# Adding the weighted states of a selective scan in DRAM instead of on VectorE

### What is the reference?

```python
x = x + 0.5 * ffn(layernorm(x))                  # FP4 blocks of 16; 256 -> 704 -> 256
x = x + mixer(layernorm(x))
x = x + 0.5 * ffn(layernorm(x))

def mixer(x):                                    # x: (16, 1024, 256) over the chip
    xp = rmsnorm(x) @ w_in                       # 256 -> 2 * 512
    x_ssm, x_gate = split(xp)
    u = silu(causal_conv4(x_ssm) + conv_b)
    dt_low, B, C = split(u @ w_x)                # 16, 16, 16
    delta = softplus(dt_low @ w_dt + 2 * b_dt)
    A = -exp(A_log)                              # (512, 16)
    for t in range(1024):                        # h: (512, 16)
        h = exp(delta[t, :, None] * A) * h + (delta[t] * u[t])[:, None] * B[t]
        y[t] = sum over n of h[:, n] * C[t, n]
    y = y + u * D
    return (y * silu(x_gate)) @ w_out + x
```

### What does the change do?

y no longer lives in SBUF. For each unit `skip` writes u*D as a first tile of 128 x 2048 floats (1 MB), which a plain DMA stores into a buffer in DRAM. In each step ScalarE scales all four turned tiles into one of two such tiles in SBUF, and GpSimd issues one accumulating DMA of 1 MB that adds it to the buffer; each waits until the one before has landed, and a tile is written again only when the DMA that read it has landed. At the unit's end the sum is read back into SBUF (`y_back`, the space of `conv_in`) for `turn_y`. VectorE's `accumulate`, TensorE's `keep` and its bank go, and that bank becomes the second bank of `turn_h`. The scheduler gets estimates for the new pieces (680 ns for a scaling; 1000 ns for the issue of an add and 7000 ns until it lands). The diff, cut to its core:

```diff
-KEPT = (0,)
-MIX_BANK, TURNED, DECAY_BANKS = 5, (2,), (6, 7)
+MIX_BANK, TURNED, DECAY_BANKS = 5, (2, 4), (6, 7)
+NDEC, NST, NB, NTERM = len(DECAY_BANKS), 3, 3, 2
+TERMS = NS + 1
+term_of = lambda m: m // NS * TERMS + 1 + m % NS
...
+        step("SP", 100, "skip_out", u, after=[("ACT", "skip", u, ND - 1)], lag=4000)
...
+        step("SP", 100, "y_in", u, after=[("POOL", "add_up", NS * (u + 1) - 1)] + [sp(u + 1, 1)] * (u + 1 < NU), lag=5000)
...
-                step(reader(k), 570 if k in KEPT else 663, "accumulate", m, k,
-                     after=[("PE", "turn_h", m, k), ("ACT", "skip", u, ND - 1)] + [("PE", "keep", m - 1, k)] * (k in KEPT))
-                if k in KEPT:
-                    step("PE", 896, "keep", m, k, after=[("ACT", "accumulate", m, k)] + [("DVE", "keep_out", u - 1)] * (n == 0))
-        step("DVE", 660, "keep_out", u, after=[("PE", "keep", NS * (u + 1) - 1, KEPT[-1])])
+                step("ACT", 680, "term", m, k, after=[("PE", "turn_h", m, k), ("ACT", "skip", u, ND - 1)] +
+                     ([("POOL", "add_up", m - NTERM)] if n >= NTERM else [("SP", "skip_out", u)] * n))
+            step("POOL", 1000, "add_up", m, after=[("ACT", "term", m, UK - 1), ("POOL", "add_up", m - 1)] +
+                 [("SP", "skip_out", u)] * (n == 0), lag=7000)
...
-        y = sb("y", [P, 2, UK, DI])
+        terms = sb("terms", [P, NTERM, UK, DI])
-        kept = sb("kept", [P, DI])
+        y_rows = nc.dram_tensor("y_rows", (NU, P, UK * DI), F32, kind="Internal").ap()
+        y_back = conv_in[:, :, 0:UT]
...
+        def landed(term):
+            u, n = divmod(term, TERMS)
+            return (S["added"], 16 * (NS * u + n)) if n else (S["skipped"], 16 * (u + 1))
...
+                def skip_out(u):
+                    sp.wait_ge(*freed("skip", u, ND - 1))
+                    sp.dma_start(y_rows[u], flat(terms[:, TERMS * u % NTERM])).then_inc(S["skipped"], 16)
+                def y_in(u):
+                    sp.wait_ge(S["added"], 16 * NS * (u + 1))
+                    sp.wait_ge(S["delta_done"], delta_no(min(u + 1, NU - 1)))
+                    sp.dma_start(y_back, y_rows[u].rearrange("p (k d) -> p k d", d=DI)).then_inc(S["y_in"], 16)
...
+                def add_up(m):
+                    u, n = divmod(m, NS)
+                    g.wait_ge(S["term_done"], UK * (m + 1))
+                    if m:
+                        g.wait_ge(S["added"], 16 * m)
+                    if n == 0:
+                        g.wait_ge(S["skipped"], 16 * (u + 1))
+                    g.dma_start(y_rows[u], flat(terms[:, term_of(m) % NTERM]), accum_op=ALU.add).then_inc(S["added"], 16)
...
                 def skip(u, d):
                     a.wait_ge(*filled("skip", u, d))
+                    if d == 0 and u:
+                        a.wait_ge(*landed(TERMS * u - NTERM))
...
-                def accumulate(m, k):
+                def term(m, k):
                     u, n = divmod(m, NS)
-                    if k in KEPT:
-                        a.wait_ge(S["hT_ps"], UK * m + k + 1)
+                    a.wait_ge(S["hT_ps"], UK * m + k + 1)
+                    if k == 0:
                         if n == 0:
                             a.wait_ge(*freed("turn_c", u))
...
+                        if term_of(m) >= NTERM:
+                            a.wait_ge(*landed(term_of(m) - NTERM))
+                    A.activation(terms[:, term_of(m) % NTERM, k, :], bank(TURNED[k % len(TURNED)]), ACT.Copy,
+                                 scale=csb[:, u % 2, k, NS + n:NS + n + 1]).then_inc(S["term_done"], 1)
...
                 def turn_y(u, d, _):
                     bank_is_free("turn_y", u, d)
                     if d == 0:
-                        t.wait_ge(S["y_acc"], len(BY_VECTOR) * NS * (u + 1))
-                        t.wait_ge(S["kept_out"], u + 1)
+                        t.wait_ge(S["y_in"], 16 * (u + 1))
...
-                def accumulate(m, k):
-                    if k in KEPT:
-                        return
...
-                    V.scalar_tensor_tensor(y[:, u % 2, k, :], bank(TURNED[k % len(TURNED)]), csb[:, u % 2, k, NS + n:NS + n + 1],
-                                           y[:, u % 2, k, :], ALU.mult, ALU.add).then_inc(S["y_acc"], 1)
```

More of the change, by code:

```diff
@@ L36 @@
 RMS_EPS = 2.0 ** -23
-KEPT = (0,)
-MIX_BANK, TURNED, DECAY_BANKS = 5, (2,), (6, 7)
-NDEC, NST, NB = len(DECAY_BANKS), 3, 3
+MIX_BANK, TURNED, DECAY_BANKS = 5, (2, 4), (6, 7)
+NDEC, NST, NB, NTERM = len(DECAY_BANKS), 3, 3, 2
+TERMS = NS + 1
+term_of = lambda m: m // NS * TERMS + 1 + m % NS
 TO_STEP = float(2 ** 22)
@@ L73 @@
 BY_SCALAR = [(which, u) for which, u in GROUPS if u > 0 and which != FFN2 or u + 1 < NU and which == FFN2]
-BY_VECTOR = [k for k in range(UK) if k not in KEPT]
 CHUNK = FF // 2
@@ L106, in step @@
         key = (engine, name, *args)
-        if engine == "POOL" and name != "load" or engine == "DVE" and (name in PORT_STEPS or PORT_PARTS.intersection(args)):
+        if engine == "POOL" and name not in ("load", "add_up") or engine == "DVE" and (name in PORT_STEPS or PORT_PARTS.intersection(args)):
             on_port.add(key)
@@ L121, in schedule @@
     LATER = {"ffn_out", "h_turn", "x_turn", "h_step", "x_step", "project_out", "accumulate", "softplus", "keep_resid",
-             "keep_out", "turn_y", "feed", "gate_up", "skip", "delta_u", "h_turn_rest", "down", "scan", "project_x"}
+             "turn_y", "feed", "term", "add_up", "skip_out", "y_in", "gate_up", "skip", "delta_u", "h_turn_rest", "down", "scan", "project_x"}
     for part, ns, lag in ((("gate", 0), 60, 4100), (("gate", 1), 120, 4500), (("up", 0), 60, 6000), (("up", 1), 120, 6400),
@@ L223, in schedule, with use @@
     uses, last_on, last_use = {}, {}, [None, ("ACT", "weight", "down", 0, "place")]
-    def use(name, *args, parts, readers, bank=MIX_BANK):
+    def use(name, *args, parts, readers, bank=MIX_BANK, also=()):
         free_no, free = last_on.get(bank, (0, ("ACT", "weight", "down", 0, "place")))
@@ L234, in use @@
             same = engine == readers[-1][0] == last_use[1][0]
-            step(engine, ns, name, *args, after=[before], follows=last_use[1:] * same)
+            step(engine, ns, name, *args, after=[before, *also], follows=last_use[1:] * same)
             before = (engine, name, *args)
@@ L269, in mixer_start @@
             fetch(m + n)
-        use("turn_c", u, parts=[(150, [("ACT", "project_x", u), ("DVE", "accumulate", NS * (u - 1) - 1, UK - 1)])],
+        use("turn_c", u, parts=[(150, [("ACT", "project_x", u), ("ACT", "term", NS * (u - 1) - 1, UK - 1)])],
             readers=[("ACT", 160)], bank=next_bank())
         for d in range(ND):
-            use("project_dt", u, d, parts=[(856, [("ACT", "project_x", u), ("ACT", "accumulate", NS * (u - 1) - 1, KEPT[0])])],
+            use("project_dt", u, d, parts=[(856, [("ACT", "project_x", u), ("ACT", "term", NS * (u - 1) - 1, UK - 1)])],
                 readers=[("ACT", 1142)], bank=next_bank())
@@ L299, in mixer_start @@
         for d in range(ND):
-            use("skip", u, d, parts=[(940, [])], readers=[("ACT", 480)], bank=next_bank())
+            use("skip", u, d, parts=[(940, [])], readers=[("ACT", 480)], bank=next_bank(), also=[("POOL", "add_up", NS * u - 2)])
+        step("SP", 100, "skip_out", u, after=[("ACT", "skip", u, ND - 1)], lag=4000)
     sp = lambda u, k: ("DVE" if u == 0 or k == 0 else "POOL", "softplus", u, k)
@@ L309, in gated @@
         def gated(d, bank=MIX_BANK):
-            use("turn_y", u, d, parts=[(450, [("DVE", "accumulate", NS * (u + 1) - 1, UK - 1), ("DVE", "keep_out", u),
-                                              ("POOL", "keep_resid", min(u + 1, NU - 1))])],
+            use("turn_y", u, d, parts=[(450, [("SP", "y_in", u), ("POOL", "keep_resid", min(u + 1, NU - 1))])],
                 readers=[("DVE", 600)], bank=bank)
@@ L353, in mixer_scan @@
                 t = UK * m + k - len(TURNED)
-                step("PE", 470, "turn_h", m, k, after=[("DVE", "scan", m, 1), (reader(t % UK), "accumulate", t // UK, t % UK)] +
+                step("PE", 470, "turn_h", m, k, after=[("DVE", "scan", m, 1), ("ACT", "term", t // UK, t % UK)] +
                      [("ACT", "skip", 0, ND - 1)] * (t < 0))
-                step(reader(k), 570 if k in KEPT else 663, "accumulate", m, k,
-                     after=[("PE", "turn_h", m, k), ("ACT", "skip", u, ND - 1)] + [("PE", "keep", m - 1, k)] * (k in KEPT))
-                if k in KEPT:
-                    step("PE", 896, "keep", m, k, after=[("ACT", "accumulate", m, k)] + [("DVE", "keep_out", u - 1)] * (n == 0))
-        step("DVE", 660, "keep_out", u, after=[("PE", "keep", NS * (u + 1) - 1, KEPT[-1])])
-    reader = lambda k: "ACT" if k in KEPT else "DVE"
+                step("ACT", 680, "term", m, k, after=[("PE", "turn_h", m, k), ("ACT", "skip", u, ND - 1)] +
+                     ([("POOL", "add_up", m - NTERM)] if n >= NTERM else [("SP", "skip_out", u)] * n))
```

(35 more changed lines are left out.)

7 lines of the change are left out of this document (removed).

### What did one profiled run look like?

The page is one execution under the profiler, slowest core; times in us unless marked ns, Lnnn a source line. Parts: engine busy times, 40 slices in busy tenths (PEclk is TensorE's granted clock), DMA queues, the critical chain, the costliest instruction groups (busy, mean ns, idle before and its releaser), DMA issues.

```text
span 946.1 us, 9728 instructions; the slowest of 8 cores (935.2 to 946.1 us)
## 1 busy us (share of the span) xinstructions
PE 717.8 (76%) x2900; PEld 446.0 (47%) x2900; DVE 823.4 (87%) x1051; ACT 491.3 (52%) x1018; POOL 486.1 (51%) x357
## 2 busy tenths in 40 slices
PE   0269998777867589787766989976668787878997
PEld 0236545433534355553544564453345554455664
DVE  5669889899798999989979989899899999998782
ACT  1735576854745346765734667573355464542231
POOL 1344413833597555764596463457646485642211
PEclk9999998896895789898898999887678998988996
DMA  7200000100000001010001000100100101100000
GB/s 187 67 0 1 1 35 8 38 23 25 23 22 34 23 23 33 13 34 12 23 23 34 23 21 19 30 12 28 34 23 28 34 29 39 28 6 6 11 12 18
DMA packets 20389, 25.65 MB, mean 27 GB/s; under 512 B 5536, under 2 KB 11552, under 8 KB 20336
## 3 DMA queue, kind: packets, MB, share of 16 engines
q1 hardware_dynamic: 20336, 25.02, 9.0%
HBM read 22.79 MB, written 2.23 MB: 26 GB/s over the span
## 4 chain that ended last, share of the span: by engine, by line
PE 41%; DVE 29%; issue 16%; ACT 10%; SPq 2%; DMA 1%; POOL 1%; DVEq 0%; ACTq 0%; POOLq 0%
PE ps L1209 10%; DVE state L1369 9%; PE ps L1145 8%; PE ps L1236 7%; DVE y L1392 6%; PE ps L1155 3%; DVE conv L1315 3%; PE ps L1123 2%; SPq L634 2%; PE ps L1182 2%; ACT ps L968 2%; ACT kept L990 1%; PE ps L1107 1%; PE ps L1130 1%; PE ps L1099 1%
## 5 line engine op out<-in xcount | busy, mean ns | idle before, releaser
L772 POOL TENSOR_TENSOR state<-du,b_sb 128x1024 f32<-128x1024 f32 x128 | 310.4, 2443 | 220.4 <-PE ps L1145 199.7
L1369 DVE TENSOR_TENSOR_SCAN state<-ps,state 128x1024 f32<-128x1024 f32 x128 | 291.5, 2278 | 10.4 <-ACT ps L968 9.9
L1145 PE MATMUL ps<-ident,state 128*128 128x128 f32 x1024 | 190.5, 316 | 123.6 <-DVE y L1392 99.3
L1145 PEld LDWEIGHTS ps<-ident,state 128*128 128x128 f32 x1024 | 134.1, 159 | 230.8 <-DVE y L1392 156.4
L968 ACT ACTIVATE ps<-delta,a_neg 128x511 f32<-128x511 f32 x256 | 167.1, 683 | 138.6 <-DVE state L1369 138.2
L1209 PE MATMUL ps<-wgu,xqT 128*128 128x352 f32 x512 | 183.5, 490 | 15.0 <-ACT wgu L837 9.1
L1392 DVE SCALAR_TENSOR_TENSOR y<-ps,csb,y 128x512 f32<-128x512 f32 x192 | 141.6, 737 | 38.9 <-PE ps L1145 38.1
L1209 PEld LDWEIGHTS ps<-wgu,xqT 128*128 128x128 f32 x512 | 96.3, 203 | 68.6 <-issue 36.0
L1236 PE MATMUL ps<-wd,hqT 128*128 128x256 f32 (+1 forms) x384 | 107.3, 417 | 3.1 <-ACT hqT L1043 3.1
L1236 PEld LDWEIGHTS ps<-wd,hqT 128*128 128x128 f32 (+1 forms) x384 | 74.0, 205 | 34.3 <-issue 18.0
L805 POOL TENSOR_TENSOR hq<-hq,h_scale 128x704 f32<-128x704 f32 x32 | 45.2, 1414 | 80.6 <-DVE hq L545 80.6
(11 more groups left out here) (149 smaller groups left out, 1018.5 us busy)
## 6 DMA issues: line engine op xcount, KB each, us to landing
b_sb<-b_rows SPq DMA_DIRECT2D x64, 256.0 KB, 3.2
tokens<-in_L_attn_x SPq DMA_DIRECT2D x4, 512.0 KB, 8.2
out<-tokens SPq DMA_DIRECT2D x16, 128.0 KB, 1.7
win<-in_L_attn_w_in SPq DMA_DIRECT2D x1, 1024.0 KB, 12.1
y<-in_L_ffn_w_down SPq DMA_DIRECT2D x1, 704.0 KB, 13.1
delta<-in_L_ffn_w_gate SPq DMA_DIRECT2D x1, 512.0 KB, 4.7
du<-in_L_ffn_w_up SPq DMA_DIRECT2D x1, 512.0 KB, 7.9
wout<-in_L_attn_w_out SPq DMA_DIRECT2D x1, 512.0 KB, 12.0
```

Source lines behind the costliest of these rows:

```text
L772: ins = G.tensor_tensor(state[:, m % NST, of, :], du[:, u % 2, of, :], b_sb[:, m % NB, :].unsqueeze(1).to_broadcast([P, ND // 2, UT]), ALU ...
L1145: last = T.transpose(bank(TURNED[k % len(TURNED)])[:, d * P:(d + 1) * P], state[:, m % NST, d, k * P:(k + 1) * P], ident[:, :])
L1369: V.tensor_tensor_scan(flat(state[:, m % NST, of, :]), flat(decay[:, at:at + ND // 2, :]), flat(state[:, m % NST, of, :]), 0.0, ALU.mult, ...
```

### What were the times without the change?

| | |
|---|---|
| time, median of 3 (lowest to highest) | 949.95 us (942.29 to 988.42) |
| profiled execution: its time / span of its slowest core | 947.98 us / 946.1 us |
| spans of the eight cores | 935.2 to 946.1 us |
| VectorE (DVE) busy | 823.4 us (87%) |
| TensorE matmuls (PE) busy | 717.8 us (76%) |
| ScalarE (ACT) busy | 491.3 us (52%) |
| GpSimd (POOL) busy | 486.1 us (51%) |
| DMA, mean over the span | 27 GB/s |
| chain that ended last, by engine | PE 41%, DVE 29%, issue 16%, ACT 10% |

### Faster or slower?

The edit cost 3.7% of the run time.

The changed kernel takes 983.66 us (median; 975.78 to 989.9), the kernel before 948.27 us beside it: a ratio of 1.0366, 95% interval 1.0291 to 1.0441, so 3.7% slower where 7% faster was forecast.

What follows compares the result with a forecast made beforehand. VectorE was taken to bound the scan stage, busy 641 of 700 us. 95 us won, less 12 to 15 at the end and three seams of 5, net about 70: 880 us, 8 times in 10 between 840 and 970.

Steps and rivals of the forecast that it cites:

- the 142 us taken off VectorE: Scan stage: 192 weighted adds leave VectorE, 142 us, all of it counted as lying on the bounding engine.
- four engines level afterwards: Scan stage after the change: VectorE near 497 us, ScalarE 513, GpSimd 476, TensorE 455, each in program order.
- 95 us won at 85% fill: Scan stage: at 85% fill ScalarE's 513 us need about 605 us, 95 less than before the change.
- ScalarE's 513 us: Scan stage: ScalarE scales 256 tiles in place of 64, plus 131 us, making it the fullest engine at 513 us.
- An accumulating megabyte: Each scan step's 1 MB accumulating transfer: guessed at 7 to 8 us, under the 9.5 us step.
- The seams between units: Three seams, where skip tile, terms and read-back share two buffers: 5 us each given back.
- the last add and the read-back: Before the last output projection: last add, then the 1 MB read of the sum, some 12 to 15 us given back.
- The forecast's own way to the other side: Adds land after 12.5 us, GpSimd queued behind; 64 make the stage 800 us, kernel about 1065; slower by over 2%: 0.18.

### Why was the prediction wrong?

The kernel was to go from 948 to 880 us and went to 983.66 us. **Main cause: the 142 us taken off VectorE won only a small part of what was booked for them, and accumulating in DRAM cost more than was won.** With the same megabyte stored plainly in place of added, and nothing else changed (the sum is then lost), the kernel took 934.3 us. That is 11 us less than the 945.5 us of the kernel before beside it, where 70 had been forecast. Adding in place of storing made it 983.7 us, 49 more (45 by the ratios to the kernel before).

1. *All of VectorE's 142 us were put on the engine that bounds the stage, with four engines level afterwards and 95 us won at 85% fill.* This step failed. In the kernel before, with VectorE's weighted adds cut to a quarter of their columns and nothing else changed, 77 us of VectorE's adds went and the kernel gained 24 us, from 945.7 to 922.1. A busy share of 92% in the stage said that VectorE had work, not that its work was what others waited for. The 85% had no row behind it: after the change the fullest engine, VectorE, was busy 574 of the stage's 720 us, 80%.

2. *Where it went: VectorE beside GpSimd.* VectorE was to be busy 497 us in the stage and was busy 574. Most of the difference is stretch: the time by which its operations exceed the fastest tenth of their own kind rose from 45 to 106 us. Beside GpSimd's feed, VectorE's operations with two operands in SBUF mostly took far longer (a tap of the convolution 2009 ns in the mean of all cores, apart from it 754), and its small tensor_scalar too. Its scans (2286 and 2280 ns), its operations out of PSUM, and its reductions and reciprocals on SBUF did not; a reduction's row, before and after:

```profile
L540 DVE TENSOR_REDUCE x_abs<-xq 128x16 f32<-128x256 f32 x32 | 13.0, 406 | 3.8 <-ACT xq L846 3.6
L543 DVE TENSOR_REDUCE x_abs<-xq 128x16 f32<-128x256 f32 x32 | 13.0, 407 | 3.7 <-ACT xq L868 2.9
```

While the feed ran (313 us), VectorE used to spend 95 us on operands in PSUM, the weighted adds above all, and 65 us on SBUF alone. After the change it is 29 and 116 us. Rows of the trace after, GpSimd first, then VectorE (start, us, engine, line), then a wait of TensorE (us in total, times, longest):

```profile
509.01 0.87 POOL L799 DMA_DIRECT2D y_rows<-terms  x1
509.62 9.53 POOL L785 TENSOR_TENSOR state<-du,b_sb 128x1024 f32<-128x1024 f32 x4
518.87 1.12 POOL L799 DMA_DIRECT2D y_rows<-terms  x1
519.48 5.17 POOL L785 TENSOR_TENSOR state<-du,b_sb 128x1024 f32<-128x1024 f32 x2
```

```profile
509.74 15.21 DVE L547 SCALAR_TENSOR_TENSOR xq<-xm,xq 128x256 f32<-128x256 f32 x1
```

```profile
PE ps L1221 <- DVE hm L1452: 13.0, 2, 12.7
```

The 128x256 operation, 418 ns in the median, began 0.12 us after a feed and ended at 524.95 us, 0.3 us after the sixth feed; TensorE stood 12.7 us for the VectorE operation behind it. The Trainium skill, page "SBUF — State Buffer", section "SBUF: two separate sides", says that GpSimd and VectorE share a pair of ports as an exclusive lock, held for a whole instruction by whichever starts first, and that on VectorE's side this concerns operations with two inputs in SBUF or in a mode that uses two ports. The trace agrees, 15.2 us, and shows that the one that waits did not get its turn between one feed and the next. Over the kernel the stretch beside the feed rose from 28 to 88 us. That it costs time is shown by halving the feed (256 of its 512 tokens): with the adds cut to 64 KB the changed kernel went from 957 to 912 us and the stretch beside the feed from 94 to 40, with GpSimd at 1% of the chain that ended last either way; the kernel before went from 945.7 to 937.1 us only.

3. *ScalarE's 513 us were to set the new pace.* Wrong: with the scalings cut by 78 us the kernel with 64 KB adds stayed at 957 us. The scan's wait for ScalarE's decays rose from 10 to 83 us, but it fell only from 72 to 61 us when ScalarE had that much less to do, so the length of the moved scalings is some 10 us of it. ScalarE waits for the scan and the scan for ScalarE by turns, through two PSUM banks; that the adds used to fill these turns fits the rows, but is argued, not shown.

4. *An accumulating megabyte was guessed at 7 to 8 us, under a step of 9.5.* The mechanism was seen, its size missed: 9.2 us from issue to landing, with GpSimd standing 110 us for landings and a median of 10.25 us from issue to issue. A plain store of the same megabyte landed in 5.1 us and made the kernel 934 us; letting two adds be in flight, 966 us. Landing is not the whole of it. With adds of 64 KB, which landed in 3.0 us, the kernel took 957 us and the median from issue to issue was still 9.87 us. In another order, planned for a landing after 2 us, those adds took 929.5 us (one execution), 16 less than before; planning the megabyte 2 us longer, as measured, made it worse, 1022 us. How the 49 us divide between landing, the issue on GpSimd (0.90 us in place of 0.60) and an order that was made round a slow add is open.

5. *The seams between units were put at 5 us each, the last add and the read-back at 12 to 15.* The seams cost twice that; the end cost 10 us more than before from the last scan on, and 22 from the last scaling on (96 us to the end of the span, where 74 followed the last weighted add). Cut at the starts and ends of the scans, the traces give (mean of the eight cores, us; a seam runs from the start of a unit's last step to the start of the next unit's first):

```
                       before   adds of  adds of  64 KB, order  1 MB stored
                                  1 MB    64 KB   for 2 us        plainly
up to the first scan    157.3    151.0    151.5      157.4         152.3
scans without seams     665.3    654.9    639.3      636.9         629.3
three seams              26.9     57.5     56.4       34.2          43.6
after the last scan      91.0    100.7    100.7       91.6         100.6
```

Within the units the change thus won 10 us, and 36 with plain stores, where 95 were forecast for the stage; the seams and the end gave back 40, with 64 KB adds as well. The other order for these won 2 us within the units and 31 at the seams and the end. At the first seam, GpSimd's program in the trace reads:

```profile
320.05 0.90 POOL L799 DMA_DIRECT2D y_rows<-terms  x1 [0.57 <-DMA y_rows<-terms]
...
331.06 0.37 POOL L814 TENSOR_TENSOR state<-state,first_decay 128x2 f32<-128x2 f32 x1
347.87 0.90 POOL L799 DMA_DIRECT2D y_rows<-terms  x1 [16.45 <-ACT terms L1012]
```

27.8 us lie between two adds, some 17 more than the median step, and GpSimd stands for ScalarE's scalings, not for a landing; at the other two 26.4 us each.

The forecast's own way to the other side, an add too slow with GpSimd standing behind it, did happen in part, at 9.2 us in place of the 12.5 it asked for; it looked too small because 95 us had been booked as won.

What stays open: why 1 MB stored plainly (934 us) beats 64 KB added (957 us), what raised the scan's wait for the decays, what TensorE's lower clock cost, and how far the time moves with the order alone.

### What carries over to other kernels?

Before taking work off the busiest engine, shorten that work alone in place and see what the time does: here 77 us were worth 24. Work that reads PSUM can be the filler that lets VectorE run beside GpSimd; take it away and operations on two SBUF operands must stand in its place (here 60 us more stretch). An accumulating DMA is not priced by its bytes alone: here a megabyte added cost 49 us more than the same megabyte stored, and 64 KB added still 23 us more. Price the seams between units from the trace too: here they took 31 us more, where 15 had been put down.

### What did the runs show of the hardware that was not expected?

- One VectorE operation on two SBUF operands (128x256, 418 ns in the median) took 15.2 us, through six GpSimd feeds issued one behind the other. Reductions and reciprocals on SBUF kept their time beside the feed (a reduction of 256 columns 399 ns in the mean of all cores, 410 apart from it).
- An accumulating 1 MB DMA from SBUF to DRAM landed in 9.2 us, a plain one in 5.1 us; in the transfers themselves a row of 8 KB took 629 against 320 ns. The Trainium skill's fit for a DMA issued by GpSimd, page "DMA: Bandwidth & Descriptors", section "Anatomy of one DMA — SWDGE (gpsimd) path", gives by estimate 4.4 us for 1 MB; the plain store here is near it, 5.1 us, and the accumulating one twice it.
- The issue of an accumulating DMA held GpSimd for 0.90 us, of a plain one 0.60 us, and the 64 KB one cost the same 0.90 us as the megabyte.
- TensorE's mean granted clock fell from 0.89 to 0.83 with its busy share at 69% in place of 76%, and the gate and up matmuls of the feed-forward layers went from 490 to 512 ns each; no run separates what this cost.
